# Filler matrix products in TensorE's waits of the first two tiles of each attention stack

## The edit

A table names a stack, a step counted from the start of that stack, and a part of it, with a number of filler products. `pe_proj` and `pe_qk_t` issue that many before they wait. It is 33 fillers in the first stack and 44 in the second, 77 in all, all into bank 7. For steps and parts that are not in the table nothing is issued.

```diff
--- before.py
+++ after.py
@@ -55,6 +55,10 @@
 RSQ_OPS, NORM_OPS = 4, 5
 MASKED = -1e30
 NVEC = 9
+EARLY = {(0, 0, "proj", 2): 4, (0, 0, "proj", 3): 3, (0, 0, "proj", 4): 3, (0, 0, "proj", 5): 3, (0, 1, "proj", 0): 4,
+         (0, 0, "qk_t", 0): 11, (0, 2, "proj", 0): 5,
+         (1, 0, "proj", 2): 4, (1, 0, "proj", 3): 3, (1, 0, "qk_t", 0): 15, (1, 1, "proj", 0): 5, (1, 1, "proj", 2): 5,
+         (1, 1, "proj", 3): 3, (1, 1, "qk_t", 0): 9}
 
 
 GK = 32
@@ -290,6 +294,12 @@
             if s == last:
                 PE.wait_ge(S["v_ev"], 2 * last + 2)
                 pe_busy(products, bank[0])
+
+        def pe_early(s, *part):
+
+            products = EARLY.get((stack_of(s), s - STACKS[stack_of(s)][0]) + part)
+            if products:
+                pe_busy(products)
 
         def pe_norm(stage):
 
@@ -446,6 +456,7 @@
         def pe_proj(s, c):
 
             layer = STEPS[s][0]
+            pe_early(s, "proj", c)
             PE.wait_ge(S["xs_hi"], s + 1)
             PE.wait_ge(S["wconv"], THIRDS * layer + c * THIRDS // NCH + 1)
             bank_c = proj_bank(s, c)
@@ -476,6 +487,7 @@
 
         def pe_qk_t(s, g):
 
+            pe_early(s, "qk_t", g)
             qk_bank(s, g)
             PE.wait_ge(S["rot_done"], QKC * s + g + 1)
             for i in range(4):
```

## The computation

```python
def attn_layer(x, Wqkv, qs, ksc, Wo):          # 16 heads of 64, window 32
    q, k, v = split_heads(x @ Wqkv)            # 128 -> 3 * 1024
    q = l2norm(q) * qs
    k = l2norm(k) * ksc
    q = q * cos * scale + rotate_half(q) * sin * scale
    k = k * cos / scale + rotate_half(k) * sin / scale
    out = local_attention(q, k, v)             # own window and the one before
    return out @ Wo

def ffn_layer(x, g, bln, W1, b1, W2, b2):
    xn = layernorm(x) * g + bln
    a, gate = split(xn @ W1 + b1)
    return a * gelu(gate) @ W2 + b2
```

## The kernel as it stood

| what | value |
|---|---|
| time, median of 3 runs | 990.24 us (987.84 to 993.51) |
| the profiled execution's own time | 992.12 us |
| span of its slowest core (core 1) | 990.2 us |
| span of the other cores | 980.1 to 986.8 us |
| mean granted TensorE clock, by core | 0.968 to 0.978 |
| busy: TensorE, its weight loads | 877.6 us (89%), 650.3 us |
| busy: VectorE, ScalarE, GpSimd | 740.5, 671.7, 631.4 us |
| filler products (L285) | 242, 63.9 us busy |

### One profiled run, no edit

The page is one execution under the profiler, slowest core; times in us unless marked ns, Lnnn a source line. Parts: engine busy times, 40 slices in busy tenths (PEclk is TensorE's granted clock), DMA queues, the critical chain, the costliest instruction groups (busy, mean ns, idle before and its releaser), DMA issues. The chain is left out here.

```text
span 990.2 us, 35747 instructions; the slowest of 8 cores (980.1 to 990.2 us)
## 1 busy us (share of the span) xinstructions
PE 877.6 (89%) x14606; PEld 650.3 (66%) x14606; DVE 740.5 (75%) x1256; ACT 671.7 (68%) x1237; POOL 631.4 (64%) x544
## 2 busy tenths in 40 slices
PE   8768999999999999997899775799989989899987
PEld 3246787777878778786643222577767777677765
DVE  4768999999898998985127995578767777677742
ACT  3347888888888888886337542476777677667854
POOL 2279688787778788783402772667777777677530
PEclk9979999999999999999899998799999999999999
DMA  8423443433424424435010000225434343442320
GB/s 241 120 64 77 99 96 78 129 90 99 111 74 115 125 61 117 116 75 148 2 64 1 1 0 0 66 52 127 103 89 121 81 124 69 119 97 66 85 69 9
DMA packets 61064, 83.67 MB, mean 84 GB/s; under 512 B 14820, under 2 KB 32104, under 8 KB 60776
## 3 DMA queue, kind: packets, MB, share of 16 engines
q1 hardware_dynamic: 60904, 81.40, 32.3%
HBM read 37.11 MB, written 0.20 MB: 38 GB/s over the span
## 5 line engine op out<-in xcount | busy, mean ns | idle before, releaser
L847 DVE TENSOR_TENSOR rot_products<-psum,rot_scaled 128x1024 f32<-128x1024 f32 x168 | 203.5, 1211 | 64.1 <-issue 39.9
L1019 POOL TENSOR_TENSOR qk_rows<-rot_products 128x512 f32<-128x512 f32 x168 | 215.2, 1285 | 49.0 <-DVE rot_products L847 49.0
L1027 POOL TENSOR_TENSOR qk_rows<-qk_rows,rnorm 128x512 f32<-128x512 f32 x168 | 173.3, 1059 | 48.3 <-DVE rnorm L874 48.3
L455 PE MATMUL psum<-wqkv_hi,xs_hi 128*128 128x512 f32 x252 | 119.8, 476 | 22.1 <-DVE rot_products L847 9.3
L689 ACT ACTIVATE squares<-psum 128x512 f32<-128x512 f32 x168 | 100.2, 596 | 52.0 <-PE psum L459 47.3
L1008 POOL TENSOR_TENSOR probs<-probs,rden 128x512 f32<-128x512 f32 x84 | 95.7, 1149 | 43.6 <-DVE rden L899 43.6
L545 PEld LDWEIGHTS psum<-probs_t,v_pairs 64*64 64x64 f32 x5376 | 90.6, 136 | 42.3 <-issue 42.2
L482 PE MATMUL psum<-ident,qk_rows 128*128 128x128 f32 x672 | 100.8, 284 | 14.5 <-POOL qk_rows L1027 12.1
L854 DVE TENSOR_REDUCE sumsq<-squares 128x8 f32<-128x512 f32 x168 | 112.5, 677 | 0.9
L545 PE MATMUL psum<-probs_t,v_pairs 64*64 64x32 f32 x5376 | 101.9, 222 | 7.9 <-issue 4.7
L459 PE MATMUL psum<-wqkv_hi,xs_lo 128*128 128x512 f32 x252 | 103.7, 411 | 0.1
(11 more groups left out here) (155 smaller groups left out, 1710.3 us busy)
## 6 DMA issues: line engine op xcount, KB each, us to landing
v_pairs<-v_rows SPq DMA_DIRECT2D x672, 64.0 KB, 2.0
wqkv_staged<-in_Wqkv SPq DMA_DIRECT2D x36, 512.0 KB, 4.7
wo<-in_Wo SPq DMA_DIRECT2D x12, 512.0 KB, 5.1
w<-in_W SPq DMA_DIRECT2D x12, 341.0 KB, 3.7
w<-in_W SPq DMA_DIRECT2D x12, 128.0 KB
mb_bc_pick<-in_mb_bc_pick SPq DMA_DIRECT2D x1, 1024.0 KB, 5.4
qk_scale<-in_qk_scale SPq DMA_DIRECT2D x1, 768.0 KB, 12.1
gla_v_w<-in_gla_v_w SPq DMA_DIRECT2D x1, 512.0 KB, 5.2
```

The source lines that it names most:

```text
L455: PE.matmul(bank_c, xh, hi, start=True, stop=False)
L847: V.tensor_tensor(m["mm"][:, c % 2, :, :].rearrange("p a (h e) -> p a h e", e=DH), ps, cos_sin, ALU.mult)\
L1019: G.tensor_tensor(m["qk"][:, s % 2, c * CH:(c + 1) * CH].rearrange(half, a=2, e=DH // 2), cos, sin[:, :, ::-1, :], ALU.add).then_inc(S["ad ...
L1027: G.tensor_tensor(part, part, m["rn"][:, s % 2, HC * c:HC * c + HC].unsqueeze(2).to_broadcast([P, HC, DH]), ALU.mult).then_inc(S["rot_done ...
```

## On the chip

The kernel needs nearly the same time, 0.43% less.

The change gives 987.14 us (median of 20 executions, 983.76 to 1028.79) against 991.26 us before (20 executions in the same comparison). The ratio is 0.9957 with a 95% interval of 0.9943 to 0.997: 4.3 us less, between 3.0 and 5.7 us. The spread above 1000 us comes from disturbed executions of both kernels, which the ratio leaves out.

What follows compares the result with a forecast made beforehand. At stack starts other engines set most waits; fillers recover only TensorE's low-clock time on the chain. Savings of 1.2 + 1.7 = 2.9 us from 990.24 us gave 987.3 us, range 984.0 to 990.6 us.

Steps and rivals of the forecast that it cites:

- Fillers fit into the waits: Waits before projections and second-stack transposes: three fillers (0.72 us) fit 0.79 us, fifteen (3.6 us) fit 4.04 us, adding nearly nothing.
- First stack, 1.2 us forecast: Start of the first stack: TensorE's low-clock time on the chain, counted as three savings of 0.4 us each.
- The transposes of the first tile and the projection behind them: First stack: eight transposes, 2.18 us at low clock against 1.09 us, counted 0.4 us; the projection behind, another 0.4 us.
- The start of the third tile: First stack, start of its third tile: 0.4 us saved at the full clock.
- Second stack, 1.7 us forecast: Start of the second stack: 0.8 us for transposes and projections plus about 0.9 us in the second tile.
- 0.8 us in the first tile: Second stack: transposes (2.08 us) and six projection products (2.7 us) speed up, but later transposes wait for GpSimd; 0.8 us saved.
- 0.9 us in the second: Second stack, second tile at clock 0.50: row-maximum product and the exponential behind it come about 0.9 us earlier.
- The rest starts that much earlier: Program outside the stack starts: unchanged, and should start earlier by the 2.9 us saved.
- The way to the other side: Clock falls despite fillers, each takes twice as long, 4 us land on the path: 994 us; slower by over 0.5%: 0.06.
- The other condition: Within the slower case: three fillers before a projection last 1.4 us against a wait of 0.79 us, at five or six places.

## Review

### Why the prediction was right

**The cause.** The part of the gain that is traced to a cause, 2.75 of 4.3 us, comes from TensorE's clock in the start-up of each stack, its first two tiles. There TensorE waits for VectorE and GpSimd between short bursts, and its granted clock fell to 0.50, the 1.2 GHz level, so that its own transposes and projections, which the other engines wait for in turn, took up to twice as long. With the fillers in the waits the clock is 1.00 (2.4 GHz) in both places on all cores but one, and the two start-up stretches (from the first projection of a stack to its 15th in the first stack and its 13th in the second, both in the third tile, mean of the cores) take 31.37 and 35.23 us in place of 32.66 and 36.69 us: 1.29 + 1.46 = 2.75 us. With the same 77 products cut to 16 columns each the clock still fell to 0.50 in both places, the stretches took 32.24 and 36.83 us, and the kernel was no faster than before (ratio 0.9994, 0.9977 to 1.001). So the clock is the cause of these 2.75 us, and not the presence of the instructions.

**The time.** 987.3 us was forecast and 987.14 us measured, and 2.9 us of saving against 4.3 us by the ratio (3.0 to 5.7 us). The mechanism's shown share, 2.75 us, is close to the forecast. That the two times agree within 0.2 us is luck: the kernel before, on which the forecast was built, took 990.24 us in three executions and 991.26 us in twenty. On another chip the same change gave 1.0 us by the slowest core (2.7 less to 0.7 more) and 2.1 us by the mean of the cores. In the two profiled executions on the first chip the mean span fell by 3.5 us. Outside the two stretches, the part between them became 2.1 us shorter, 1.4 us of it in the last norm ahead of the second stack (9.15 to 7.77 us), and the part behind them 1.0 us longer. What moved these parts stays open.

**Fillers fit into the waits.** They were to add nearly nothing, and they add nearly nothing: three fillers sit in a wait of 0.79 us for VectorE and the projections still start 1.73 us apart, against 1.72 us before; the fifteen in the wait for GpSimd ahead of the second stack's first transposes end 1.30 us before TensorE may go on. This isn't because they are free: with twice as many, the kernel took 1004.56 us against 998.85 us for the change beside it.

**First stack, 1.2 us forecast, 1.3 us measured,** but shared otherwise than was counted. The transposes of the first tile and the projection behind them were to give 0.4 us each. From the first projection of the stack to the start of the one behind the transposes the time fell from 19.66 to 19.38 us (0.3 us), and to the start of the one after that from 21.27 to 20.62 us, so the two terms gave 0.65 us together. Some 0.2 us of that was gone again at the first projection of the third tile (27.44 to 26.96 us). The start of the third tile was to give 0.4 us, and the gain grew there from 0.5 to 1.3 us, by 0.8 us: that term was half of what was measured. Before the change the third tile's last projections ahead of the second tile's transposes ran at 0.50 on core 1, the transposes came late and then waited for ScalarE to empty a bank. On core 3 the clock happened to be 1.00 from 70 to 80 us, with no filler, and its first stretch took 31.63 us, where the other seven took 32.77 to 32.83 us. The transposes of the kernel before, core 1 and then core 3, whose stacks start at 45.74 and 46.36 us:

```profile
75.81 1.59 PE L482 MATMUL psum<-ident,qk_rows 128*128 128x128 f32 x8
78.13 0.66 PE L482 MATMUL psum<-ident,qk_rows 128*128 128x128 f32 x4 [0.73 <-ACT q_t L706]
```

```profile
75.52 0.65 PE L482 MATMUL psum<-ident,qk_rows 128*128 128x128 f32 x4 [0.20 <-POOL qk_rows L1027]
...
77.61 0.63 PE L482 MATMUL psum<-ident,qk_rows 128*128 128x128 f32 x4 [0.43 <-POOL qk_rows L1027]
```

**Second stack, 1.7 us forecast, 1.5 us measured.** The forecast was 0.8 us in the first tile and 0.9 us in the second. Core 1 before and after: the third tile's input is rounded (xs_hi, on ScalarE) 643.12 - 607.78 = 35.34 us after the start of the stack before, and 634.69 - 600.82 = 33.87 us after the change, 1.47 us earlier. The second tile's input, behind the first tile's transposes and projections, comes 17.37 - 16.69 = 0.7 us earlier, where 0.8 us was counted, which leaves 0.8 us for the second tile against 0.9 us. The lines of ScalarE, before and then after:

```profile
625.15 0.32 ACT L664 ACTIVATE xs_hi<-x_stream 128x128 fp32r<-128x128 f32 x1
...
643.12 0.32 ACT L664 ACTIVATE xs_hi<-x_stream 128x128 fp32r<-128x128 f32 x1
```

```profile
617.51 0.31 ACT L676 ACTIVATE xs_hi<-x_stream 128x128 fp32r<-128x128 f32 x1
...
634.69 0.31 ACT L676 ACTIVATE xs_hi<-x_stream 128x128 fp32r<-128x128 f32 x1
```

**The rest starts that much earlier.** This held within the noise. The clearest sign is the kernel with twice the fillers: its stretches were 7.5 us longer than with the change, and its mean span 7.4 us (standard error 0.6 us). The fillers of one stack alone shortened only that stack's stretch. They gave 1.0 us for the first stack (3.0 less to 1.0 more) and 2.3 us for the second (0.3 to 4.3 us less), which fits, but is too uncertain to show it.

**The way to the other side:** a slower kernel, 994 us, needed a clock that falls in spite of the fillers, at five or six places. It fell at one place, on one core of eight, core 7 in the first stack, behind the longest wait that the fillers leave open (1.62 us). The same 1.62 us stayed open on the other seven cores, and their clock held:

```profile
64.21 0.66 PE L494 MATMUL psum<-ident,qk_rows 128*128 128x128 f32 x4 [1.62 <-POOL qk_rows L1039]
65.21 2.18 PE L494 MATMUL psum<-ident,qk_rows 128*128 128x128 f32 x8 [0.35 <-POOL qk_rows L1039]
67.04 0.78 PE L466 MATMUL psum<-wqkv_hi,xs_hi 128*128 128x512 f32 x1
```

Its transposes took 2.18 us, as on core 1 before the change, and its first stretch was the longest, 32.15 us against 31.15 to 31.37 us on the others. So the saving goes with the clock core by core, too. The other condition, fillers longer than their wait, is what costs time: twice the fillers took 7.4 us more by the mean span.

**Lost clock is not lost time.** On core 1 the clock lost in the six windows of 10 us from 50 to 80 and from 610 to 640 us comes to (0.34 + 0.17 + 0.17 + 0.36 + 0.16 + 0.50) x 10 = 17.0 us of full-speed time, and getting all of it back shortened its two stretches by 1.6 + 1.6 = 3.2 us, because most of TensorE's waits end with another engine. The Trainium skill (TensorE: Matmul & The Clock Gate, Terms) puts the penalty of a throttled clock at about the throttled time times the share of the clock that is missing; the estimate by it would be those 17 us. The trace disagrees for this stage, which other engines pace. Over whole cores the two come nearer: between the slowest and the fastest core of the change,

```profile
core 2: 986.2 us, clock 0.981
core 3: 973.9 us, clock 0.995
```

the clock differs by 0.014 x 980 us = 13.7 us and the span by 12.3 us. These two are the extremes; over all eight cores of that execution the span grows by 0.76 us for each us of clock lost.

### What to carry to other kernels

Filler products pay where a low clock and a TensorE that others wait for meet, and they must fill most of the wait and be no longer than it. Products of 16 columns did not hold the clock, and twice the number cost 7.4 us. How much of a wait may stay open was not measured: 1.62 us held on seven cores of eight and 1.30 us on all. Price the gain by walking the chain at both clocks, group by group, and not by the clock that the profile shows as lost; here 17 us of it were worth 3 us. A gain of this size is smaller than what scattered low-clock stretches put between the cores of one execution, so read it from a stretch that begins at the change, averaged over all cores, and take the slowest core's time for the result only.

### What the runs showed that was not expected

On both other chips most cores ran at a granted clock of 0.81 in the first part of the program, in each of the five kernels traced there. The change itself there, core 1, windows:

```profile
50.00:80.00 30.00, 26.85 (x228) 15.10 (x227) 22.82 (x33) 14.25 (x29) 23.93 (x21) 0.81 0.26 65
80.00:170.00 90.00, 87.56 (x1649) 73.67 (x1649) 79.23 (x127) 67.88 (x128) 67.77 (x60) 0.81 0.33 80
180.00:400.00 220.00, 209.67 (x4217) 173.64 (x4214) 203.78 (x338) 183.27 (x341) 172.00 (x150) 1.00 0.39 100
```

It lasted until some 175 us. In the full pipeline four steps then took 181.08 - 107.04 = 74.04 us, 18.5 us a step, in place of 171.24 - 102.86 = 68.38 us, 17.1 us a step, at 1.00 on the first chip (starts of `xs_hi` on ScalarE, core 1). The start-up stretch took 31.44 us against 31.37 us: the first tiles hardly feel 0.81, as the other engines pace them, and they do feel 0.50 (32.66 us). The kernel before took 999 us on these chips and 991 us on the first. The Trainium skill (TensorE: Matmul & The Clock Gate, Seeing it yourself) tells of a peak-current limit that takes a whole die to 13/16 of the clock, 81.2%, when three or more of its cores run dense matrix products; 0.81 agrees with the level. That it is this limit, no run here shows, nor why it ended at 175 us; in the kernel with the first stack's fillers alone, cores 2 and 3 stayed at 1.00 while cores 0 and 1 of their die were at 0.81, which does not fit a limit on the whole die.

The second surprise is the distance between the span of the slowest core and the mean of the cores, averaged over the executions: 4.3 us for the change on the first chip (985.3 against 981.1 us), 7.0 us on the last (996.0 against 989.0 us) and 5.3 us for the kernel before there (996.4 against 991.1 us). On the last chip that difference of 1.7 us hid most of the 2.1 us that the cores had gained on average.
